# Routing of the last batch one block sooner with its exp as a power on GpSimd, wide closing additions, and closing transfers on two queues

## The chip, the cores and the metric

The kernel runs on one NeuronCore of a Trainium2 chip. Its engines are TensorE (PE, matmul; PEld is its weight load), VectorE (DVE), ScalarE (ACT), GpSimd (POOL) and SyncE (SP), each with its own instruction stream; streams meet through semaphores, and DMA transfers are issued from an engine's stream. The metric is the device time of one execution, in microseconds (us), median of three runs.

## What is computed

One transformer block on four batches of 512 tokens of width 128: layer norm with modulation, causal attention with 16 heads, a gated residual; then again a layer norm with modulation, a mixture of 16 experts of which each token takes four, and a gated residual.

```python
h = _layernorm(x) * (1 + ca) + sa
x = x + ga * attention(h)              # q, k with rotary embedding, causal softmax, 16 heads of 64, wo
h = _layernorm(x) * (1 + cb) + sb
x = x + gb * ffn(h)
# ffn:
logits = -dist2(x, keys) + x @ rw.T + rb
topv, topi = jax.lax.top_k(logits, 4)
w = softmax(topv)
hidden = gelu(einsum('bld,efd->blef', x, w1) + b1)     # 16 experts, F = 512
exp_out = einsum('blef,edf->bled', hidden, w2) + b2
fused = sum(w[..., None] * take_along_axis(exp_out, topi[..., None], axis=2), axis=2)
```

## The kernel before

**Attention** runs over 32 units (batch by batch, eight pairs of heads each), with four steps per unit, one for each 128 queries; the engines work staggered by a few steps. On ACT `exps` (L777) turns the scores of a step into probabilities and `evacuate` (L784, L786) takes their transposes out of PSUM for the next matmul. At an odd step `exps` stands ahead of `evacuate`, at an even one behind it.

**Mixture of experts.** Tokens are not multiplied by all experts: each of a token's four rows is scattered by POOL (`send`, L1445, an indirect DMA from `hb_words` to `xg` in DRAM) to a region of its expert, and PE works on 79 blocks of 128 such rows. Blocks 0 to 16 hold batches 0 and 1, 17 to 32 batch 2, 33 to 78 batch 3 (the batches are numbered from 0, so batch 3 is the last). For each block J:

- SP loads the tile of rows (`load_tile`, L405 to L410) eleven buffers round. It reads the page from a table in SBUF, waits until the block eleven back has freed the buffer (`pair_here`, set by DVE's L1260, and `tr_mm`), and at blocks 17 and 33 also until the batch's scatter has landed (L405). Ahead of tile 33, and behind tile 32, it issues 16 fills (`fill`, L414 and L415) that clear the ends of batch 3's regions in `xg`, and `load_tile(33)` waits for them too (L407).
- PE does 12 matmuls `pair` (L459 to L461), two transposes of the tile after next (L649), one matmul L675 and eight matmuls L678 for block J-2. That is 23 a block.
- ACT does `gelu` (L828), the output rows of J-2 (L848) and, at even J, `take_turned` (L838); DVE copies the block's expert (`place_expert`, L1252 to L1263) and does `take_turned` at odd J.
- POOL scatters the weighted output rows to `yk` (`give`, L1457).

**Routing of the last batch** lies between these blocks, as jobs that the loops place by the number of the block: `TAIL` says at which block PE (and ACT) do a job, and a list of `if J == ...` does the same in DVE's loop. The steps depend on each other: `wo` (attention's output matmul, summed by DVE L1058) -> POOL `add_attention` (L1424, L1426) -> DVE `statistics` -> POOL `rsqrt` (L1389, a power with exponent -0.5) -> DVE `normalise` -> POOL `scale_tokens` (L1431, L1433) -> PE and ACT `ln2` (L803, L804) -> ACT `row_round` (L808) -> POOL `rows_low` (L1437); and logits, `choose` (the four best), ACT `top_exps` (L812, the exp of 16 columns, at block 14), DVE `weights_of`, `ranks`, `slots_of`, `plan` (the table of blocks). POOL's order is fixed by its stream: eight sends of batch 2 stand between the steps named, the last four of them behind `rows_low(3)`; then six `give`, the 16 sends of batch 3, and the other 73 `give`.

**The end.** The 16 output tiles are summed in two halves of eight. SP loads the four rows of each token of a tile from `yk` (`load_rows`, L421 to L424; tiles 0 to 3 into `ot`, 4 to 7 into `pt_all`), first half while the last blocks run, second half when the last `give` has landed. DVE's `add_up` sums a tile in three operations (L1322 a reduction, L1323, L1324), four tiles of the first half at blocks 71, 73, 75 and 77, then nine more; POOL sums the last three (L1465 to L1468). SP stores all tiles (`store_tile`, L433), and the program ends at L112.

## Time and profile before

| | |
|---|---|
| median of 3 runs | 667.42 us (666.16 to 668.58) |
| profiled execution, its own time | 669.76 us |
| its span in the profile | 668.0 us |
| PE busy | 589.3 us, 88% |
| DVE / ACT / POOL busy | 69% / 62% / 58% |
| attention ends on PE | about 451 us |
| blocks 33 to 78 | 541 to 643 us |
| last sums, stores and end | 643 to 668 us |

The profile is one execution; the chain of waits follows the work that ended last back to what released it, the timeline of an engine gives its operations in order with the idle time before each, and the windows give the busy time of each engine and the granted TensorE clock of a stretch. A start plus a duration is an end.

### The profile page before, as it was taken

How to read it: one execution, taken by the hardware profiler on the slowest of the kernel's cores; microseconds unless marked ns; L12 is line 12 of the kernel's file. 1: busy time of each engine (PE TensorE's matmuls, PEld its weight loads, DVE VectorE, ACT ScalarE, POOL GpSimd, SP SyncE). 2: the span in 40 equal slices, each digit the busy share in tenths (PEclk: the TensorE clock that was granted, in tenths of full speed). 3: DMA queues.
4: the chain of work that ended last, by engine and by line, in shares of the span. 5: the costliest groups of instructions: out<-in, count | busy, mean ns of one | idle time of the engine just before them, and what ended most of it. 6: DMA issues, size and time to landing. Idle time of an engine off the chain costs nothing. (4 is left out here: it accounts for less than half of the span.)

```text
span 668.0 us, 15477 instructions
## 1 busy us (share of the span) xinstructions
PE 589.3 (88%) x4980; PEld 398.4 (60%) x4980; DVE 463.8 (69%) x1078; ACT 412.4 (62%) x1239; POOL 390.2 (58%) x414
## 2 busy tenths in 40 slices
PE   5689999999899999899989989979986999999940
PEld 4245565565456456446445645647875989999830
DVE  5486886775766977855897675975867656665764
ACT  3476666675664676764567566555664677777630
POOL 0756454557742477965456788514664777765433
PEclk9899999999999999998999989999989899999985
DMA  7122232232211222122121222221023334323333
GB/s 247 64 89 99 80 110 93 81 114 89 80 62 49 78 81 72 58 74 79 43 89 64 74 84 73 70 64 55 22 61 103 119 105 117 97 89 114 121 94 107
DMA packets 41682, 57.82 MB, mean 87 GB/s; under 512 B 8323, under 2 KB 23955, under 8 KB 41347
## 3 DMA queue, kind: packets, MB, share of 16 engines
q1 hardware_dynamic: 36002, 46.41, 21.8%
q0 software_dynamic: 5600, 10.43, 4.4%
q8 instruction: 41, 0.67, 0.5%
q14 instruction: 39, 0.31, 0.2%
HBM read 28.56 MB, written 16.56 MB: 68 GB/s over the span
## 5 line engine op out<-in xcount | busy, mean ns | idle before, releaser
L777 ACT ACTIVATE p_sb<-pair,row_max 128x128 f32<-128x128 f32 (+3 forms) x256 | 132.7, 527 | 53.3 <-DVE row_max L996 52.8
L996 DVE TENSOR_REDUCE row_max<-pair 128x2 f32<-128x256 f32 (+3 forms) x128 | 104.8, 819 | 47.7 <-PE pair L609 46.9
L1400 POOL TENSOR_TENSOR qk<-raw,rot_s 128x512 f32<-128x512 f32 x64 | 82.7, 1291 | 84.1 <-PE pair L609 64.5
L1395 POOL TENSOR_TENSOR raw<-raw,rope 128x512 f32<-128x512 f32 x64 | 86.5, 1352 | 61.9 <-DMA rot_s<-raw 61.4
L606 PE MATMUL pair<-qk 64*128 64x384 f32 (+3 forms) x512 | 106.4, 493 | 6.7 <-DVE vo L979 5.0
L621 PE MATMUL turned<-ident,p_sb 128*128 128x128 f32 x640 | 97.7, 284 | 11.1 <-ACT pt_all L784 5.5
L1457 POOL DMA_INDIRECT yk<-vo,row_of x79 | 81.8, 1036 | 41.3 <-issue 16.3
L621 PEld LDWEIGHTS turned<-ident,p_sb 128*128 128x128 f32 x640 | 73.1, 143 | 35.5 <-ACT p_sb L777 18.4
L828 ACT ACTIVATE qk<-pair,raw 128x128 f32<-128x128 f32 x212 | 60.6, 369 | 32.9 <-PE pair L461 32.9
L1445 POOL DMA_INDIRECT xg<-hb_words,slot x64 | 65.3, 1021 | 23.0 <-issue 13.6
L637 PE MATMUL bank<-pt_all,vo 128*64 128x256 f32 (+3 forms) x512 | 76.1, 439 | 1.9 <-issue 1.9
L737 ACT ACTIVATE raw<-bank,bqk 128x512 f32<-128x512 f32 x64 | 44.1, 689 | 47.2 <-PE bank L461 43.9
L970 DVE TENSOR_TENSOR rot_s<-rot_s,rope 128x512 f32<-128x512 f32 x64 | 63.2, 987 | 11.8 <-DMA rot_s<-raw 11.5
L1004 DVE COPY pt_all<-turned 128x256 f32<-128x256 f32 (+2 forms) x96 | 51.6, 538 | 20.8 <-PE turned L621 20.4
L637 PEld LDWEIGHTS bank<-pt_all,vo 128*64 128x64 f32 x512 | 35.4, 137 | 43.7 <-issue 36.1
L606 PEld LDWEIGHTS pair<-qk 64*128 64x128 f32 x512 | 39.6, 189 | 31.1 <-issue 28.6
L777 ACT ACTIVATION_READ_ACCUMULATOR p_sb<-pair,row_max 128x1 f32 x256 | 52.1, 204 | 0.0
L786 ACT ACTIVATE pt_all<-turned 128x256 f32<-128x256 f32 (+2 forms) x96 | 46.9, 489 | 4.9 <-PE turned L621 4.8
L609 PEld LDWEIGHTS pair<-future_b,ident_b 128*128 128x128 bf16 x256 | 14.6, 97 | 57.9 <-issue 54.1
L678 PE MATMUL turned<-rot_s,qk 128*128 128x128 f32 x320 | 47.2, 292 | 0.0
L678 PE MATMUL turned<-p_sb,qk 128*128 128x128 f32 x312 | 46.1, 292 | 0.0
L459 PE MATMUL pair<-vo,raw 128*128 128x128 f16 x212 | 39.0, 222 | 4.1 <-DVE p_sb L1258 3.2
(235 smaller groups left out, 1205.0 us busy)
## 6 DMA issues: line engine op xcount, KB each, us to landing
rot_s<-raw SPq DMA_DIRECT2D x128, 128.0 KB, 2.0
vo<-xg SPq DMA_DIRECT2D x79, 80.0 KB, 1.9
fw<-in_w SPq DMA_DIRECT2D x16, 258.0 KB, 2.9
stage<-in_w SPq DMA_DIRECT2D x16, 256.0 KB
xg<-in_dummies SPq DMA_DIRECT2D x7, 480.0 KB, 4.5
ot<-yk SPq DMA_DIRECT2D x8, 256.0 KB, 4.2
pt_all<-yk SPq DMA_DIRECT2D x8, 256.0 KB, 5.1
xg<-in_blank SPq DMA_DIRECT2D x16, 80.0 KB
```

The lines of the kernel that those rows point to most:

```text
L606: mm(pair[i % 2][:, a, 0:n], qk[rows, u % 2, 0, i * 128:(i + 1) * 128], qk[rows, u % 2, 1, 0:n], start=True, stop=False, skip_group_check= ...
L621: last = nc.tensor.transpose(bank[2 + a][:, j * 128:(j + 1) * 128], p_sb[i][a][:, j * 128:(j + 1) * 128], ident[:, :])
L637: last = mm(bank[1][a * 64:a * 64 + 64, j * 128:S], vo[b % 2][:, hp, j, a * 64:a * 64 + 64], pt_sb[a][:, 4 * j:3 * j + QT, :], start=j == ...
L678: last = mm(dst, g_f32[J % GR][:, cols], w2_now[J % W2R][:, cols], start=False, stop=f == FT - 1)
L777: A(p_sb[i][a][:, 0:n], pair[i % 2][:, a, 0:n], ACT.Exp, bias=row_max[u % 2][:, k:k + 1], scale=-1.0, accum_out=row_sum[u % 2][:, k:k + 1] ...
L828: A(g_f32[J % GR][:, cols], bank[4 + J % 2][:, cols], ACT.Gelu, bias=b1_now[J % W1R][:, f:f + 1], scale=1.0 / WS).then_inc(gelu_done, 1)
L970: v.tensor_tensor(rot_s[m][:, :], rot_s[m][:, :], rope[:, 1, :], ALU.mult).then_inc(sin_done, 1)
L996: v.tensor_reduce(row_max[u % 2][:, 2 * i:2 * i + 2], pair[i % 2][:, :, 0:(i + 1) * 128], axis=AX.X, op=ALU.min).then_inc(maxed, 1)
L1395: g.tensor_tensor(raw[m][:, :], raw[m][:, :], rope[:, 0, :], ALU.mult).then_inc(cos_done, 1)
L1400: g.tensor_tensor(qk[:, u % 2, m, :], raw[m][:, :], rot_s[m][:, :], ALU.add).then_inc(rot_sum, 1)
L1445: g.indirect_dma_start(out=xg, out_offset=bass.IndirectOffsetOnAxis(ap=slot[:, b, tile, k:k + 1], axis=0), in_=hb_words[:, b, tile * (ROW ...
L1457: g.indirect_dma_start(out=yk, out_offset=bass.IndirectOffsetOnAxis(ap=row_of[:, J:J + 1], axis=0), in_=y_sb[J % YR], in_offset=None).then ...
```

## The change

Four things are done.

**Jobs sooner.** `TAIL` and DVE's list move the last batch's `wo`, its layer norm, logits, choice and weights by one block ahead, ranks and the slots by one or less, and the plan of its blocks and the last table to later ones (20, 21 and 23 instead of 19, 20 and 21; 26 instead of 22). `row_round` stands at block 10 instead of 11. In attention's last unit `evacuate` stands ahead of `exps` at odd steps as well.

**exp as a power.** `top_exps` of the last batch, with the activation table that ACT loads for it and the one that it loads back, goes away. POOL raises e to 16 columns instead (`last_exps`: a memset, then one power of 128x16), between the last four sends of batch 2 and the first `give`.

**Wide additions.** POOL's three sums and DVE's reductions go away. DVE sums several tiles by four plain additions or multiplications: four tiles at block 73, four after the last block, then of the second half two, two and four.

**Two queues.** In the second half SP loads tiles 0 to 3 and stores 0 to 5, and ACT's queue loads 4 to 7 and stores 6 and 7.

```diff
-TAIL = {2: ("n", UNITS - 1), 4: ("wo", B - 1, 1), 6: ("table", 1), 11: ("ln2", B - 1), 13: ("logit", B - 1),
-        16: ("count", B - 1), 21: ("table", 2)}
+TAIL = {2: ("n", UNITS - 1), 3: ("wo", B - 1, 1), 5: ("table", 1), 10: ("ln2", B - 1), 12: ("logit", B - 1),
+        15: ("count", B - 1), 25: ("table", 2)}
 SENDS = {B - 2: [n for n in range(2 * HP + 1)], B - 1: [0, 1, 2, 3, 4, 6, 7, 9, 10, 12, 13, 15, 16, 16, 16, 16, 18]}
 SENDS_LATER = [2, 8, 10, 12, 16]
 GIVEN_FIRST = 6
-ADD_UP = [71, 73, 75, 77]
-BY_POOL = 3
-LAST_ORDER = [0, 5, 1, 2, 6, 3, 7, 4]
+FIRST_SUM = 73
+SUMS = [[(0, 4), (4, 8)], [(0, 2), (2, 4), (4, 8)]]
...
+        def y_tiles(n, end_n):
+
+            part = (ot_all, pt_flat)[n // QT][:, n % QT * TOPK * E:(n % QT + end_n - n) * TOPK * E]
+            return part.rearrange("p (n k e) -> p n k e", k=TOPK, e=E)
...
+        def rows_given(engine, half):
+
+            for s in range(YR):
+                engine.wait_ge(given[s], 16 * len(range(s, (FIRST_HALF, BLOCKS)[half], YR)))
+
+        def load_rows(engine, half, n):
+
+            if half:
+                engine.wait_ge(fin[0], n // QT + 1)
+            rows = slice((half * 2 * QT + n) * 512, (half * 2 * QT + n + 1) * 512)
+            engine.dma_start(y_tiles(n, n + 1).squeeze(1), yk[rows, :].rearrange("(p k) e -> p k e", k=TOPK)).then_inc(picked[n], 16)
+
+        def store_tile(engine, half, n, done):
+
+            t = half * 2 * QT + n
+            engine.wait_ge(fin[half], [n < end_n for _, end_n in SUMS[half]].index(True) + 1)
+            engine.dma_start(out[t * 128:(t + 1) * 128, :], x_tok[:, t, :]).then_inc(done, 16)
...
                 load_tile(J)
             sp.wait_ge(mid_free, JOB_DONE[("wo", B - 1, 1)])
+            rows_given(sp, 0)
             for n in range(2 * QT):
-                load_rows(0, n)
+                load_rows(sp, 0, n)
             for n in range(2 * QT):
-                store_tile(0, n)
-            for n in LAST_ORDER:
-                load_rows(1, n)
-            for n in LAST_ORDER:
-                store_tile(1, n)
-            sp.wait_ge(stored, 16 * B * QT)
+                store_tile(sp, 0, n, stored)
+            rows_given(sp, 1)
+            for n in range(QT):
+                load_rows(sp, 1, n)
+            for n in range(QT + 2):
+                store_tile(sp, 1, n, stored)
+            sp.wait_ge(stored, 16 * (4 * QT - 2))
+            sp.wait_ge(stored_act, 16 * 2)
...
-                if i % 2 and u < UNITS:
+                first = i % 2 == 1 and u < UNITS - 1
+                if first:
                     exps(u, i)
                 if 0 <= g - LAG < STEPS:
                     evacuate(g - LAG)
-                if i % 2 == 0 and u < UNITS:
+                if not first and u < UNITS:
                     exps(u, i)
...
-                if J == 11:
+                if J == 10:
                     row_round(B - 1)
-                if J == 14:
-                    top_exps(B - 1)
+            rows_given(act, 1)
+            for n in range(QT, 2 * QT):
+                load_rows(act, 1, n)
+            for n in range(QT + 2, 2 * QT):
+                store_tile(act, 1, n, stored_act)
...
-                    dve.wait_ge(top_exp, b + 1)
+                    if b < B - 1:
+                        dve.wait_ge(top_exp, b + 1)
+                    else:
+                        dve.wait_ge(top_exp_last, 1)
...
-            def add_up(half, n):
-
-                t = half * 2 * QT + n
+            def add_up(half, n, end_n):
+
+                t, many = half * 2 * QT + n, end_n - n
                 dve.wait_ge(gates_kept, 2)
-                dve.wait_ge(picked[n], 16 * (half + 1))
-                total = mid[:, n % 4 * E:(n % 4 + 1) * E]
-                step(v.tensor_reduce(total, y_sel[n].rearrange("p k e -> p e k"), axis=AX.X, op=ALU.add))
-                step(v.tensor_tensor(total, total, gate_b[:, t // QT, :], ALU.mult))
-                v.tensor_tensor(x_tok[:, t, :], x_tok[:, t, :], total, ALU.add).then_inc(fin[half], 1)
+                for tile in range(n, end_n):
+                    dve.wait_ge(picked[tile], 16 * (half + 1))
+                rows = y_tiles(n, end_n)
+                total = mid[:, 0:many * E].rearrange("p (n e) -> p n e", n=many)
+                gate = gate_b[:, t // QT, :].unsqueeze(1).broadcast_to([128, many, E])
+                step(v.tensor_tensor(rows[:, :, 0:2, :], rows[:, :, 0:2, :], rows[:, :, 2:4, :], ALU.add))
+                step(v.tensor_tensor(total, rows[:, :, 0, :], rows[:, :, 1, :], ALU.add))
+                step(v.tensor_tensor(total, total, gate, ALU.mult))
+                v.tensor_tensor(x_tok[:, t:t + many, :], x_tok[:, t:t + many, :], total, ALU.add).then_inc(fin[half], 1)
 
             for J in range(2, BLOCKS + 1):
                 if J < BLOCKS:
                 last = B - 1
                 if J == 3:
                     job_on_dve(TAIL[2])
-                if J == 5:
-                    job_on_dve(TAIL[4])
+                if J == 4:
+                    job_on_dve(TAIL[3])
+                if J == 6:
+                    take_table(1)
                 if J == 7:
-                    take_table(1)
-                if J == 8:
                     dve.wait_ge(added, B)
                     statistics(last)
-                if J == 9:
+                if J == 8:
                     normalise(2, last)
-                if J == 14:
+                if J == 13:
                     take_logits(last)
                     choose(last, 0)
-                if J == 15:
+                if J == 14:
                     choose(last, 1)
                     choose(last, 2)
+                if J == 15:
+                    choose(last, 3)
                 if J == 16:
-                    choose(last, 3)
                     weights_of(last, 0)
+                    ranks(last)
                 if J == 17:
-                    ranks(last)
                     weights_of(last, 1)
+                    weights_of(last, 2)
                 if J == 18:
-                    weights_of(last, 2)
                     slots_of(last, 0)
-                if J == 19:
                     slots_of(last, 1)
-                    plan(2, 0)
-                if J == 20:
-                    plan(2, 1)
-                if J == 21:
-                    plan(2, 2)
-                if J == 22:
+                if 20 <= J < 24 and J != 22:
+                    plan(2, (0, 1, 1, 2)[J - 20])
+                if J == 26:
                     take_table(2)
-                if J in ADD_UP:
-                    add_up(0, ADD_UP.index(J))
-            for n in range(len(ADD_UP), 2 * QT):
-                add_up(0, n)
-            for n in range(2 * QT - BY_POOL):
-                add_up(1, n)
+                if J == FIRST_SUM:
+                    add_up(0, *SUMS[0][0])
+            add_up(0, *SUMS[0][1])
+            for some in SUMS[1]:
+                add_up(1, *some)
...
+            def last_exps():
+
+                step(g.memset(base_e[:, :], math.e))
+                pool.wait_ge(shifted, B)
+                powers = w4[:, B - 1, :, :].rearrange("p t k -> p (t k)")
+                g.tensor_tensor(powers, base_e[:, :], powers, ALU.pow).then_inc(top_exp_last, 1)
...
             sends(B - 2, range(*SENDS_LATER[3:5]))
+            last_exps()
             for J in range(GIVEN_FIRST):
                 give(J)
             sends(B - 1, range(QT * TOPK))
             for J in range(GIVEN_FIRST, BLOCKS):
                 give(J)
-            for n in range(2 * QT - BY_POOL, 2 * QT):
-                add_up(n)
```

Three places show how the instructions stand. In the rows, the operation's output stands left of the arrow and its inputs right of it, then the shape and how often it stands in a row.

ACT at the end of attention, from the last steps of the last unit on: `p_sb` are probabilities (`exps`), `pt_all` their transposes taken out of PSUM (`evacuate`), `ot` attention's result. Before:

```order
L795 ACTIVATE ot<-bank 128x512
L777 ACTIVATE p_sb,row_sum<-pair,row_max 128x256 x2
L786 ACTIVATE pt_all<-turned 128x3x128
L786 ACTIVATE pt_all<-turned 128x4x128
L777 ACTIVATE p_sb,row_sum<-pair,row_max 128x384 x2
L777 ACTIVATE p_sb,row_sum<-pair,row_max 128x512 x2
L784 ACTIVATE pt_all<-turned 128x2x128
L786 ACTIVATE pt_all<-turned 128x2x128
```

And now:

```order
L803 ACTIVATE ot<-bank 128x512
L794 ACTIVATE pt_all<-turned 128x3x128
L785 ACTIVATE p_sb,row_sum<-pair,row_max 128x256 x2
L794 ACTIVATE pt_all<-turned 128x4x128
L785 ACTIVATE p_sb,row_sum<-pair,row_max 128x384 x2
L792 ACTIVATE pt_all<-turned 128x2x128
L785 ACTIVATE p_sb,row_sum<-pair,row_max 128x512 x2
L794 ACTIVATE pt_all<-turned 128x2x128
```

The last `evacuate` of two tiles, L784 (now L792), moved ahead of the last pair of 512-wide `exps`, and the one of three tiles ahead of the 256-wide pair.

ACT around blocks 9 to 11, with the buffers' numbers: `qk` is the gelu's output of a block, of which the expert's buffer (`raw0`, `raw1`, `stage`) gives the bias, `vo1` the output rows, `tmp` and `mid` the last batch's rows out of PSUM (`ln2`), `hb_words` their rounded form. Before:

```order
L828 ACTIVATE qk<-pair0,raw1 128x128 x4
L838 ACTIVATE vo0<-pair1 128x256
L848 ACTIVATE vo1<-turned,pair_of 128x128
L803 ACTIVATE tmp<-bank0 128x512
L804 ACTIVATE mid<-bank0 128x512
L828 ACTIVATE qk<-pair0,stage 128x128 x4
L848 ACTIVATE vo1<-turned,pair_of 128x128
L808 ACTIVATE hb_words<-tmp 128x4x128
```

And now:

```order
L836 ACTIVATE qk<-pair0,raw0 128x128 x4
L856 ACTIVATE vo1<-turned,pair_of 128x128
L811 ACTIVATE tmp<-bank0 128x512
L812 ACTIVATE mid<-bank0 128x512
L836 ACTIVATE qk<-pair0,raw1 128x128 x4
L846 ACTIVATE vo0<-pair1 128x256
L856 ACTIVATE vo1<-turned,pair_of 128x128
L816 ACTIVATE hb_words<-tmp 128x4x128
```

`ln2` and the rounding behind it moved one block ahead, from the two sides of the block with `stage` to those of the block with `raw1` before it.

POOL from `rows_low` of the last batch to the end of its stream: `xg` are sends, `yk` gives. Before:

```order
L1437 TENSOR_TENSOR hb_words<-tmp,hb_words 128x4x128
L1445 DMA xg<-hb_words,slot 40704x160 x4
L1457 DMA yk<-vo,row_of 16128x128 x6
L1445 DMA xg<-hb_words,slot 40704x160 x16
L1457 DMA yk<-vo,row_of 16128x128 x73
L1465 TENSOR_TENSOR tmp<-pt_all 128x256
L1466 TENSOR_TENSOR tmp<-tmp 128x128
L1467 TENSOR_TENSOR tmp<-tmp,gate_b 128x128
L1468 TENSOR_TENSOR x_tok<-x_tok,tmp 128x128
```

And now:

```order
L1452 TENSOR_TENSOR hb_words<-tmp,hb_words 128x4x128
L1460 DMA xg<-hb_words,slot 40704x160 x4
L1477 MEMSET base_e 128x16
L1480 TENSOR_TENSOR w<-base_e,w 128x16
L1472 DMA yk<-vo,row_of 16128x128 x6
L1460 DMA xg<-hb_words,slot 40704x160 x16
L1472 DMA yk<-vo,row_of 16128x128 x73
L113 UNCONDITIONAL_BRANCH
```

The memset and the power came in ahead of the first six `give`, and the sums at the end (four rows, three times over) are gone, so that the last `give` is followed by the end of the program alone.

## Rows read from the trace of the kernel before

**Rows 1.** Windows: start:end, length, busy per engine (instructions), PE clock granted, DMA share, GB/s.
```profile
492.00:520.00 28.00, 18.86 (x187) 16.34 (x185) 18.83 (x82) 15.26 (x47) 15.52 (x16) 0.90 0.35 99
541.00:625.00 84.00, 83.47 (x945) 75.75 (x945) 50.42 (x164) 64.42 (x223) 57.30 (x55) 1.00 0.39 116
625.00:643.00 18.00, 16.37 (x163) 14.03 (x161) 15.69 (x42) 11.51 (x40) 8.17 (x9) 1.00 0.15 46
```
**Rows 2.** SP's waits, 450 to 668 us: total, times, longest.
```profile
SPq L408 <- DMA xg<-hb_words,slot: 30.6, 1, 30.6
```
**Rows 3.** POOL's timeline: start us, us, operation, [idle before it <- releaser].
```profile
486.94 1.16 POOL L1437 TENSOR_TENSOR hb_words<-tmp,hb_words 128x512 f16<-128x512 f32 x1 [4.60 <-ACT hb_words L808]
...
492.10 1.00 POOL L1445 DMA_INDIRECT xg<-hb_words,slot  x1 [0.30 <-issue]
...
509.16 0.96 POOL L1445 DMA_INDIRECT xg<-hb_words,slot  x1 [8.10 <-DVE slot L1138]
```
**Rows 4.** ACT's timeline, last attention unit and block 11, columns as in Rows 3.
```profile
447.65 0.69 ACT L777 ACTIVATE p_sb<-pair,row_max 128x512 f32<-128x512 f32 x1 [2.77 <-DVE row_max L996]
...
486.24 0.62 ACT L808 ACTIVATE hb_words<-tmp 128x512 f16<-128x512 f32 x1
```
**Rows 5.** SP's timeline: issue of the load of tile 17.
```profile
495.20 0.34 SPq L410 DMA_DIRECT2D vo<-xg  x1
```
**Rows 6.** Chain of waits, 505 to 546 us: start us, us, what.
```profile
513.38 0.34 SPq L410
...
534.64 4.09 DMA xg<-in_blank
...
539.59 1.85 DMA vo<-xg
```
**Rows 7.** PE's timeline, the two waits around this stretch, columns as in Rows 3.
```profile
449.51 0.87 PE L621 MATMUL turned<-ident,p_sb 128*128 128x128 f32 x4 [2.46 <-ACT pt_all L784]
...
541.49 0.28 PE L649 MATMUL pair<-ident_h,vo 128*128 128x128 f16 x2 [1.41 <-DMA vo<-xg]
```
**Rows 8.** Chain of waits, 641 to 668 us: issues and landing of loads, last sum.
```profile
647.65 0.42 SPq L424
...
648.12 4.30 DMA ot<-yk
...
659.48 0.29 DVE x_tok L1324
```
**Rows 9.** Source line 112, end of the program: durations ns, start us.
```profile
L112 POOLq DRAIN  x1: 9655/9655/9655, 658.1 to 658.1; - x1
...
L112 SPq DRAIN  x1: 7/7/7, 661.5 to 661.5; - x1
```
**Rows 10.** Windows around two of PE's idle times, columns as in Rows 1.
```profile
494.40:497.60 3.20, 0.00 (x0) 0.00 (x0) 2.17 (x9) 3.16 (x6) 2.31 (x3) 0.99 0.25 73
497.60:501.00 3.40, 3.39 (x25) 3.02 (x26) 1.21 (x4) 0.89 (x4) 2.79 (x3) 0.51 0.46 129
506.90:508.40 1.50, 0.00 (x0) 0.00 (x0) 1.40 (x6) 0.38 (x2) 0.00 (x0) 1.00 0.31 77
508.50:511.60 3.10, 2.14 (x23) 1.77 (x23) 2.10 (x11) 1.51 (x5) 1.93 (x2) 1.00 0.31 88
```
**Rows 11.** Source line 1389, the powers on POOL: min/median/max ns, first to last start.
```profile
L1389 POOL TENSOR_TENSOR rstd<-var_e,half x8: 1026/1048/1351, 5.7 to 476.1; 128x4 f32<-128x4 f32 x8
```
**Rows 12.** DVE's timeline: row numbers of blocks 16 and 21 taken.
```profile
496.11 0.15 DVE L1260 COPY pair_of<-vo 128x2 f32 x1
...
511.54 0.15 DVE L1260 COPY pair_of<-vo 128x2 f32 x1
```
**Rows 13.** Lines by form, 460 to 668 us: count, busy us, mean ns, idle before.
```profile
L1058 DVE TENSOR_TENSOR mid<-bank,mid 128x512 f32<-128x512 f32 x1 | 0.7, 692 | 2.4 <-PE bank L563 2.4
...
L1114 DVE TENSOR_TENSOR tmp<-onehot,num 128x256 f32<-128x256 f32 x1 | 0.4, 419 | 0.0
```
**Rows 14.** The page's DMA issues: KB each, median us from issue to landing.
```profile
pt_all<-yk SPq DMA_DIRECT2D x8, 256.0 KB, 5.1
```

More of the change, by code:

```diff
@@ L1 @@
+import math
 import concourse.bass as bass
@@ L228, in adaln_block @@
         found = sb("found", [128, 2])
+        base_e = sb("base_e", [128, QT * TOPK])
         slot_f = sb("slot_f", [128, QT, TOPK])
@@ L302, in adaln_block @@
         picked = [sem(f"picked{n}") for n in range(2 * QT)]
-        fin, fin_pool, stored = [sem(f"fin{g}") for g in range(2)], sem("fin_pool"), sem("stored")
+        fin, stored, stored_act, top_exp_last = [sem(f"fin{g}") for g in range(2)], sem("stored"), sem("stored_act"), sem("top_exp_last")
         def copies_by_dve(steps):
@@ L415, in fill @@
                 sp.dma_start(xg[ds(row, 128), :], blank).then_inc(filled, 16)
-            def load_rows(half, n):
-                if n == LAST_ORDER[0]:
-                    for s in range(YR):
-                        sp.wait_ge(given[s], 16 * len(range(s, (FIRST_HALF, BLOCKS)[half], YR)))
-                if half:
-                    sp.wait_ge(fin[0], n + 1)
-                sp.dma_start(y_sel[n], yk[(half * 2 * QT + n) * 512:(half * 2 * QT + n + 1) * 512, :].rearrange("(p k) e -> p k e", k=TOPK)).then_inc(picked[n], 16)
-            def store_tile(g, n):
-                t = g * 2 * QT + n
-                if g and n >= 2 * QT - BY_POOL:
-                    sp.wait_ge(fin_pool, n - 2 * QT + BY_POOL + 1)
-                else:
-                    sp.wait_ge(fin[g], n + 1)
-                sp.dma_start(out[t * 128:(t + 1) * 128, :], x_tok[:, t, :]).then_inc(stored, 16)
             for J in range(BLOCKS):
@@ L1458, in give @@
                                      in_=y_sb[J % YR], in_offset=None).then_inc(given[J % YR], 16)
-            def add_up(n):
-                t = 2 * QT + n
-                total, two = tmp[:, 0, 0:E], tmp[:, 1, 0:2 * E].rearrange("p (k e) -> p k e", k=2)
-                pool.wait_ge(picked[n], 32)
-                step(g.tensor_tensor(two, y_sel[n][:, 0:2, :], y_sel[n][:, 2:4, :], ALU.add))
-                step(g.tensor_tensor(total, two[:, 0, :], two[:, 1, :], ALU.add))
-                step(g.tensor_tensor(total, total, gate_b[:, t // QT, :], ALU.mult))
-                g.tensor_tensor(x_tok[:, t, :], x_tok[:, t, :], total, ALU.add).then_inc(fin_pool, 1)
+            def last_exps():
[3 more added lines that the diff above has]
+                g.tensor_tensor(powers, base_e[:, :], powers, ALU.pow).then_inc(top_exp_last, 1)
             rsqrt(1, 0)
```

2 lines of the change are left out of this document (removed).

## The prediction, made before the changed kernel ran

> **What bounds the kernel now.** I read the windows first, to see in which stretch an engine is full. From 541 to 625 us PE is: 83.47 of 84 us busy at a granted clock of 1.00 [rows 1]. With 23 matmuls to a block its 945 make 41.1 blocks, 2.03 us each. The change takes nothing from a block there, so it can win only ahead of block 33 and behind block 78. From 492 to 520 us PE works 18.86 of 28 us, from 625 to 643 it works 16.37 of 18 [rows 1].
>
> Next I asked what lets block 33 start, and followed SP, which loads the tiles. SP waits 30.6 us in one piece for the scatter of batch 2 [rows 2], whose last send starts at 492.10 on POOL [rows 3]. That send stands behind `rows_low`, which waited 4.60 us for ACT's rounding [rows 3], issued at 486.24 [rows 4]. When the scatter has landed, SP loads tile 17 at 495.20 [rows 5], tile 32 at 513.38 and the last of the 16 fills at 534.64; the fills land 4.09 later, tile 33 is loaded at 539.59 and needs 1.85 [rows 6], and PE takes it at 541.49 after 1.41 idle [rows 7]. From the issue of tile 17 to that of tile 32 SP needs 18.2 us, 1.21 a tile, and from there to the last fill 21.3 us, 1.33 a fill. So 47 us of SP's own pace lie between the last send and tile 33, and PE's other idle times between blocks 17 and 33 disappear in the last wait: a microsecond that PE saves there, PE waits longer at block 33. What counts is when the last send of batch 2 goes out.
>
> At the end I read the chain and the last line of the program: the last sum ends at 659.48 + 0.29 = 659.77 [rows 8], SP's end marker, the DRAIN, runs at 661.5, but POOL's runs from 658.1 for 9.655 us [rows 9], to 667.7 of a span of 668.0. The last 6.2 us are POOL's alone.
>
> **The change part by part.** The profiled execution took 669.76 us with a span of 668.0; I make the sum against that span, and take its difference off the median of 667.42.
>
> *Jobs sooner: -2.0.* `row_round` stands one block ahead on ACT, and PE, DVE and POOL do each step before it a block sooner too, so that its inputs are there. The four sends are tied to `rows_low`, so they go out a block sooner, which is 2.03. It is -0.5 if the steps on POOL (the sends between them hold their places) take up most of it, and -2.9 if the block skipped is one of the longer ones around 500 us, where PE works two thirds of the time [rows 1]. I take -2.0. Where DVE's routing now crowds, in blocks 13 to 18, its delay is inside the stretch that SP paces; the uncovered price is in the second rival. Ranks, slots and plan are wanted only by batch 3's sends, the fills and tile 33; POOL waits 8.10 for the slots at 509.16 [rows 3], and these sends then run until some 530, against fills that are issued until 534.64, so a microsecond there costs nothing.
>
> *`evacuate` ahead of `exps`: -1.5.* In the last unit ACT first waits 2.77 for a maximum, then does two exps from 447.65 on [rows 4], and only then takes the transposes for which PE has stood idle 2.46, to 449.51 [rows 7]. The transposes were there when the idle began. Ahead of the exps, they come out before 447.65, two exps of 0.69 sooner: 1.4 to 1.5 of the 2.46. The bounds are 0 (the exps then come as much later and the next step waits for them) and -2.4 (all of the idle). All later work starts sooner by it, the four sends too.
>
> *Clock: +1.5.* Tile 33 comes 3.5 sooner by the two terms above, and PE's wait for it changes with what PE does ahead of it. The loads and fills go on at SP's pace, while blocks 17 to 32 have their routing work spread thinner (the plan is two blocks later, the table loads on ACT are gone), so that PE is done with them sooner. I put the wait at some 3 us in place of 1.41. What the rows show of such a wait: after 3.20 us idle the next 3.40 us ran at 0.51, that is near the lower of the two levels, 1.2 GHz of 2.4; after 1.50 idle the next 3.10 ran at 1.00 [rows 10]. 3.40 at half rate cost 1.7. So 0 or 1.7; I take 1.5, as nearer to the row with the long wait.
>
> *exp as a power: 0.* Removed are one activation and two table loads on ACT, in the stretch that SP paces. Added on POOL are a memset and a power of 16 columns. The trace has powers of 4 columns, 1.05 us [rows 11]; 16 take between 1.05 (the time is the call's) and 4.2 (it is the columns'), and I take 4.2. POOL can begin when the last send is issued, at 492.10 + 1.00 + 0.30 = 493.4, less one block 491.4 [rows 3]; DVE asks for the weights behind `place_expert(16)`, which ends at about 496.2 [rows 12]. Cover: 4.8 us. Behind it on POOL stand six gives and then batch 3's sends, which have 8.10 to spare [rows 3]. If the cover is gone, DVE waits, `place_expert` of the next blocks comes later, and SP with it.
>
> *Sums in the last blocks: -0.5.* Four sums of a tile, three operations each, stood in DVE's loop, now one sum of four tiles. DVE additions took 0.419 at 256 columns and 0.692 at 512 [rows 13]; drawn on in a straight line, 1024 columns are an estimated 1.24. Four tiles are 1.24 + 3 x 0.692 = 3.3, two tiles 0.692 + 3 x 0.419 = 1.95. PE idles 1.63 in that stretch [rows 1]: -1.5 if nearly all of it came from the four sums, +1.5 if the lump of 3.3, which is 1.3 longer than a block, holds up DVE's copies for the next one; -0.5 lies between, nearer to a gain since three of four places are cleared.
>
> *The tail: +0.7.* Issues stand 0.47 apart (647.65, 648.12), and the third load of the second half lands at 648.12 + 4.30 = 652.42 [rows 8]; the eighth is issued five times 0.47 later, at 650.5, and lands about 5.1 after that [rows 14], at 655.6, so a tile lands every 0.64. With two queues side by side, SP's fourth tile is the last but one, 655.0. From there a sum of two and a sum of four tiles: 655.0 + 1.95 + 3.3 = 660.3, against 659.77: +0.5, and +0.2 for a second store in a queue. Bounds: -1.5 (the last sum waits only for the last load) and +3.3 (all tiles land together late, and the sums follow one by one). The rest of the first half's sums, nine before in DVE's tail, end sooner and hold up no load.
>
> *POOL's sums gone: -6.2.* POOL's end marker began at 658.1, right behind its last addition, and lasted 9.655 [rows 9]. SP's took 7 ns at 661.5. The loads of the second half wait for the last give and are under way at 648.12 [rows 8], so POOL's last work now lies before that, and 9.655 from there is over by 657.8 at the latest, before SP's end. Then SP's last store sets the end. It is 0 if the marker follows something else (first rival).
> The Trainium skill, page "VectorE: DVE Perf Modes", section "The DRAIN you can't avoid", says that the drains of the closing code are about 12 ns, constant, on all engines. SP's row agrees with 7 ns; POOL's, with 9.655 us, does not, and the measurement decides; by the page, the 6.2 us would be due to something else that stays, and the time would be the first rival's.
>
> **Sum:** -2.0 - 1.5 + 1.5 - 0.5 + 0.7 - 6.2 = -8.0. Span 660.0, median 667.4 - 8.0 = 659.4.
>
> **The rivals.**
> *First: the wait at the end stays.* POOL's long marker appears once, so nothing shows that its length counts from POOL's last instruction. If it ends a fixed time behind the last store or the last work of any engine, 6.2 us remain: 659.4 + 6.2 = 665.6. For it: POOL's own transfers had landed before the loads at 648.12 [rows 8], 10 us ahead of the marker, so none that was outstanding explains 9.655. Against: it starts within the last addition, and no other engine has it.
>
> *Second: the earlier jobs do not reach block 33.* Tile 32 may only be loaded when block 21 has read its row numbers, at 511.54 + 0.15 [rows 12]; SP issued it at 513.38 [rows 6], and as a tile takes SP 1.21 in all, it came to that wait between 512.2 and 513.4: 0.5 to 1.7 to spare, less than the 2.0. If DVE's crowded blocks come no sooner, SP runs into that wait and the 2.0 is lost: 661.4.
>
> *Third: two queues bring the rows sooner.* If the eight loads landed as the queues double, the tail would be DVE's alone and end 2.2 sooner: 657.2. For it: issues stand 0.47 apart and landings 0.64. Against: the landings are the wider of the two, so issue is not what limits.
> The Trainium skill, "Trainium Kernel Development and Optimization", section "Key Constraints", says that transfers of all queues run on the same 16 engines and that several issuers save only issue time; by it the third rival does not occur.
>
> *Fourth, slower: the power on POOL.* Its length is bounded only by a straight line from one width. Past 4.8 us each further microsecond holds DVE in block 16, then the loads of the tiles behind, and block 33 one for one. It decides at about 15 us, where 10 are lost; at 20 us the time would be 659.4 + 15.2 = 674.6. Against: that is over 1 us a column, where four took 1.05 together.
>
> **How the numbers follow.** Chances: forecast 0.60, first rival 0.20, second 0.11, third 0.05, fourth 0.04. The forecast's own spread is 2 to 3 us by the bounds above. 656.5 to 666.2 holds the forecast, the second and third rival and most of the first. This kernel's measurement tells 0.3%, 2.0 us, from no change. Below 665.4 lie the forecast, the second and third rivals and some two fifths of the first: 0.84. Within 2.0 us lies the rest of the first: 0.12. Slower: 0.04.
>
> **What would show it.** The step of POOL's marker: in the new trace it starts before 648 and ends before SP's. Jobs sooner: the last send of batch 2 starts at about 488.6 and block 33 at about 538, after a PE wait over 2 us and with a stretch at half clock. The power: one operation of 1 to 5 us, DVE not idle for it. The tail: last sum 17 us after the last give has landed or less, tiles still 0.64 apart. Wrong would it be above all if the marker's end moves with SP's, or if tile 32 or the fills wait for something other than SP's own pace.

## The result, and the profile after

The changed kernel takes 661.65 us (median of 7 runs, 660.21 to 667.35) where the kernel before takes 667.42; the ratio over all runs, which is not the quotient of the two medians, is 0.9918, with an interval of 0.989 to 0.9947, so 3.5 to 7.3 us less. Forecast were 659.4 us, 8.0 less, with a range of 656.5 to 666.2.

The execution that was profiled took 667.35 us with a span of 665.5, the longest of the seven: it was 3.2 us behind the kernel before when the last attention unit began, in code that the change does not touch. Of the changed kernel there is a second profile, from the first experiment, with a span of 656.6. To compare, I count times from the last reduction `row_max` of attention on DVE, which stands at the same place in the program in all. It begins anywhere between 441.26 and 449.56 us in the thirteen profiles, so the way up to it scatters by 8 us. These are its rows, of before, of the first and of the second profile after (start us, us, operation):

```profile
446.39 1.22 DVE L996 TENSOR_REDUCE row_max<-pair 128x2 f32<-128x1024 f32 x1
```
```profile
449.56 1.22 DVE L1008 TENSOR_REDUCE row_max<-pair 128x2 f32<-128x1024 f32 x1
```
```profile
442.66 1.22 DVE L1008 TENSOR_REDUCE row_max<-pair 128x2 f32<-128x1024 f32 x1
```

The rows of the first profile after that answer to [rows 3] and [rows 7]: POOL's last send of batch 2 and the power behind it, and PE's wait for tile 33.

```profile
494.58 0.96 POOL L1460 DMA_INDIRECT xg<-hb_words,slot  x1 [0.31 <-issue]
...
495.75 3.02 POOL L1480 TENSOR_TENSOR w<-base_e,w 128x16 f32<-128x16 f32 x1
```
```profile
543.45 0.40 PE L657 MATMUL pair<-ident_h,vo 128*128 128x128 f16 x2 [4.54 <-DMA vo<-xg]
```

And those of the second:

```profile
485.53 0.96 POOL L1460 DMA_INDIRECT xg<-hb_words,slot  x1 [0.30 <-issue]
```
```profile
534.50 0.29 PE L657 MATMUL pair<-ident_h,vo 128*128 128x128 f16 x2 [4.76 <-DMA vo<-xg]
```

The window behind that wait, of the first and of the second profile, columns as in [rows 1]: 3.5 us near the lower of the two clock levels, 1.2 GHz.

```profile
543.40:546.90 3.50, 3.45 (x23) 3.08 (x24) 0.67 (x2) 0.37 (x1) 2.58 (x4) 0.54 0.44 119
```
```profile
534.50:538.00 3.50, 3.50 (x23) 3.22 (x24) 0.82 (x4) 0.37 (x1) 2.59 (x4) 0.54 0.40 112
```

The end of the program in the first profile, answering [rows 9] (durations in ns, start us): POOL's marker starts at 646.4 and is over at 656.7, while others still work; SP's, at 665.3, is the last.

```profile
L113 POOLq DRAIN  x1: 10363/10363/10363, 646.4 to 646.4; - x1
...
L113 SPq DRAIN  x1: 7/7/7, 665.3 to 665.3; - x1
```

The chain of waits there, answering [rows 8]: the landing of SP's fourth tile, the first operation of the sum of two tiles, and three of the four operations of the sum of four.

```profile
651.04 6.20 DMA ot<-yk
...
657.37 0.70 DVE ot L1340
...
659.36 1.23 DVE pt_all L1340
...
660.61 0.70 DVE mid L1341
...
662.06 0.69 DVE x_tok L1343
```

The whole way in a table, in us behind that `row_max`, each a start in the trace less 446.39, 449.56, 442.66, and so on (worked out in ns, so a difference of the rows as printed can be 0.01 off). The last three columns are experiments that come below; "both" has the jobs as before and the fills on ACT.

| | before | after, 1st | after, 2nd | jobs as before | fills on ACT | both |
|---|---|---|---|---|---|---|
| last send of batch 2 | 45.71 | 45.03 | 42.87 | 44.02 | 44.82 | 44.20 |
| PE begins with tile 33 | 95.10 | 93.90 | 91.84 | 92.49 | 89.05 | 93.25 |
| first load of the second half | 200.89 | 200.17 | 198.29 | 197.32 | 193.87 | 198.08 |
| SP's end marker | 215.13 | 215.73 | 213.77 | 212.74 | 209.30 | 213.68 |
| end of the span | 221.57 | 215.95 | 213.99 | 212.96 | 209.52 | 213.90 |

From `row_max` to the end the first profile is 5.62 us shorter than before, the second 7.58. They differ by 2.2 us at the last send already, and the experiments ask why.

### The profile page after: what moved, and what is told of

It reads as the page before. It is cut to its first block and busy times, and to the rows that moved or that the text cites. A ratio compares the mean times of both kernels' runs of the same rounds, so it can differ in the third digit from the quotient of the medians.

```text
span 665.5 us, 15458 instructions
## 1 busy us (share of the span) xinstructions
PE 591.0 (89%) x4980; PEld 398.9 (60%) x4980; DVE 455.9 (69%) x1059; ACT 409.9 (62%) x1236; POOL 388.1 (58%) x404
## 5 line engine op out<-in xcount | busy, mean ns | idle before, releaser
L614 PE MATMUL pair<-qk 64*128 64x384 f32 (+3 forms) x512 | 107.9, 499 | 6.5 <-DVE vo L991 5.0
L1472 POOL DMA_INDIRECT yk<-vo,row_of x79 | 83.3, 1055 | 42.3 <-issue 17.8
```

The costliest lines, as they stand in the source:

```text
L614: mm(pair[i % 2][:, a, 0:n], qk[rows, u % 2, 0, i * 128:(i + 1) * 128], qk[rows, u % 2, 1, 0:n], start=True, stop=False, skip_group_check= ...
L1472: g.indirect_dma_start(out=yk, out_offset=bass.IndirectOffsetOnAxis(ap=row_of[:, J:J + 1], axis=0), in_=y_sb[J % YR], in_offset=None).then ...
```

## The experiments

The kernel before was run beside the experiments in three groups, with medians of 666.33 us (beside the changed kernel once more, the jobs as before, the marker and the smaller operations), 669.0 (the exp on ACT, four fills, PE kept busy, one queue) and 665.84 (the other three). So across groups the ratios to it compare, and not the times.

**The changed kernel once more.** No edit.

> The changed kernel once more, for a second profile. Its first profiled execution took 667.35 us, 5.7 above its own median, and in its trace 3.2 us are lost before the last attention unit, where nothing was changed. Theory A (the loss of the routing jobs is built in): the copy of DVE that stands behind POOL's scaling in block 9 and PE's idle time of about 2 us behind it come back in this profile, with the half-clock stretch behind that, and the time is 661 to 662 us. Theory B (that stall was that one execution's): the stall is under 1 us in this profile, and the last send of batch 2 starts about 3.5 us sooner than in the kernel before, counted from the start.

Measured: 660.78 us, ratio 0.9913 (0.9883 to 0.9943). The stall was not in this profile, and the last send came at 42.87 instead of 45.71: 2.84 sooner. So theory B holds for this execution, though with less than its 3.5. What made the difference shows on DVE, POOL and PE in blocks 8 to 10. First profile, in this order DVE, POOL, PE:

```profile
479.45 1.91 DVE L1275 COPY pair_of<-vo 128x2 f32 x1
...
481.48 0.42 DVE L1287 TENSOR_SCALAR vo<-pair 128x256 f16<-128x256 f32 x1
```
```profile
480.05 1.28 POOL L1446 TENSOR_TENSOR tmp<-tmp,scale_b 128x512 f32<-128x512 f32 x1
481.40 1.28 POOL L1448 TENSOR_TENSOR tmp<-tmp,shift_b 128x512 f32<-128x512 f32 x1
```
```profile
482.00 0.26 PE L467 MATMUL pair<-vo,raw 128*128 128x128 f16 x1 [2.08 <-issue]
```

A copy of two columns, 0.16 us elsewhere, takes 1.91 and ends when POOL's first scaling ends. (It starts 0.60 ahead of that scaling's recorded start, so what it waited for at first the rows do not show.) Behind it on DVE stands `take_turned` of block 9 (L1287), from which PE gets its input; PE idles 2.08 until it is through. Second profile, DVE and POOL:

```profile
472.84 0.42 DVE L1287 TENSOR_SCALAR vo<-pair 128x256 f16<-128x256 f32 x1
473.61 1.48 DVE L1270 COPY raw<-fw 128x516 f32 x1 [0.35 <-issue]
475.01 1.49 DVE L1273 COPY p_sb<-fw 128x512 f32 x1
```
```profile
473.51 1.28 POOL L1446 TENSOR_TENSOR tmp<-tmp,scale_b 128x512 f32<-128x512 f32 x1
474.87 1.34 POOL L1448 TENSOR_TENSOR tmp<-tmp,shift_b 128x512 f32<-128x512 f32 x1
```

Here POOL began a few tenths later in the block, `take_turned` had slipped through ahead of it, and the same two operations held up two weight copies for the next block instead. The Trainium skill, page "SBUF — State Buffer", section "SBUF: two separate sides", says that GpSimd and those operations of DVE that run in a two-port mode or read two inputs from SBUF (the latter against a GpSimd operation that reads SBUF) share one pair of ports as an exclusive lock, and that whichever starts first has it for its whole instruction while the other waits. The weight copies of the second profile agree, if they run in such a mode, which the profile does not tell: 1.48 and 1.49 us for 0.43 and 0.42. The power of POOL in the first profile, from 495.75 to 498.77, does not, as the copies of the same two lines ran beside it undisturbed:

```profile
496.80 0.43 DVE L1270 COPY raw<-fw 128x516 f32 x1 [0.82 <-DVE onehot L1094]
497.14 0.42 DVE L1273 COPY p_sb<-fw 128x512 f32 x1
```

Of the seven profiles with the moved jobs and this scaling, five have the stall of 2.1 us and two do not.

**Jobs at the blocks of the kernel before.** `TAIL`, DVE's list and `row_round` as before; all else as changed.

```diff
-                if J == 10:
+                if J == 11:
                     row_round(B - 1)
...
-                if J == 8:
+                if J == 9:
                     normalise(2, last)
...
```

> The changed kernel with the routing jobs of the last batch at the blocks of the kernel before; everything else as changed. Theory A (one block is gained, but about 2.5 us are lost in block 9, where POOL's scaling holds up DVE's copies ahead of an odd block's take_turned): the two cancel, the time is that of the changed kernel within 1 us, 660.6 to 662.6. Theory B (the prediction's step, the jobs bring 2.0 and other steps were sized wrong): 663.6 us, 2.0 above the changed kernel.

Measured: 659.99 us, 0.9895 (0.9848 to 0.9943). Not 2 us slower: theory B is out, and the moved jobs bring nothing that can be measured here. Theory A's time fits, its account only in part, as the profile without the stall gains nothing over this one either (213.99 against 212.96 in the table). PE's longest waits from 470 to 545 us in this kernel (total, times, longest):

```profile
PE pair L657 <- DMA vo<-xg: 3.8, 2, 3.2
PE bank L596 <- DVE found L1201: 3.2, 1, 3.2
```

Two waits of 3.2 us, for tile 17 and for the plan, which the changed kernel does not have; behind them the granted clock was 0.53 and 0.63 over the next 3.4 and 3.3 us. The wait for the plan is gone in the changed kernel because PE's last `table` job moved to a later block, 25 instead of 21, and not because a job came sooner; no run separates the jobs moved ahead from those moved back. In exchange PE waits just 0.66 for tile 33,

```profile
537.32 0.28 PE L657 MATMUL pair<-ident_h,vo 128*128 128x128 f16 x2 [0.66 <-DMA vo<-xg]
```

where it waits 4.54 and 4.76 in the changed kernel, and with no stretch at half clock behind it: from the begin of tile 33 to the first load of the second half it takes 104.83 us here, 106.27 and 106.45 there.

**The marker at the end.** One POOL instruction more, behind the last sum.

```diff
             for J in range(GIVEN_FIRST, BLOCKS):
                 give(J)
+            pool.wait_ge(fin[1], 3)
+            g.memset(base_e[:, :], 0.0)
```

> The changed kernel with one memset of 128x16 more on POOL at the very end, behind a wait for the last sum of DVE; it changes nothing that is read. Theory A (POOL's end marker counts some 10 us from POOL's last instruction): the marker begins at the last sum, which lies 2.7 us ahead of the end, and the time grows by 10.0 - 2.7 = 7.3 us, to about 669. Theory B (the marker ends by itself, whatever POOL did last): the time stays within 0.3 us of the changed kernel, 661.6.

Measured: 668.86 us, 8.1 above the second run of the changed kernel; against before 1.0028 (0.9998 to 1.0058). The end of the program:

```profile
L113 POOLq DRAIN  x1: 9277/9277/9277, 657.0 to 657.0; - x1
...
L113 SPq DRAIN  x1: 7/7/7, 659.5 to 659.5; - x1
```

Theory A. POOL's marker starts with POOL's last instruction, lasts 9.3 us here, and the kernel ends with it. A memset of 0.11 us gives the whole gain of the change back.

**Smaller operations against the stall.** The last batch's scaling on POOL tile by tile.

```diff
-                g.tensor_tensor(tok_f32, tok_f32, scale_b[:, b, :]..., ALU.mult).then_inc(tok_scaled, 1)
+                parts = range(QT) if b == B - 1 else [slice(0, QT)]
+                for part in parts:
...
+                    last = g.tensor_tensor(tok_f32[:, part, :], tok_f32[:, part, :], by, ALU.mult)
+                last.then_inc(tok_scaled, 1)
...
```

> The changed kernel with POOL's scaling of the last batch (two operations of 128x512) as eight of 128x128. Theory A (DVE's copy is held for as long as one POOL operation runs): the longest copy in blocks 8 to 10 falls from 1.9 to about 0.6 us, PE's idle time there from 2.1 to under 1 us with no stretch at half clock behind it, and the time falls by 1 to 2.5 us, to 659 to 660.6. Theory B (the hold lasts until POOL is through with all of them, or the copy waits for something else): the copy stays as long or gets longer, as eight operations take about 3.6 us instead of 2.6; the time is 661.6 to 662.6.

Measured: 662.89 us, 0.994 (0.9907 to 0.9972). No better; theory B. The first copy beside it still took 1.48 us, the scaling itself got longer, and PE waited 2.26 for its result:

```profile
476.64 1.88 POOL L1449 TENSOR_TENSOR tmp<-tmp,scale_b 128x128 f32<-128x128 f32 x4
478.60 2.19 POOL L1454 TENSOR_TENSOR tmp<-tmp,shift_b 128x128 f32<-128x128 f32 x4
```

**The exp on ACT.** `last_exps` off POOL, `top_exps` behind block 13 on ACT.

```diff
+                if J == 13:
+                    top_exps(B - 1)
...
-            last_exps()
```

> The changed kernel with the last batch's exp on ACT again (behind block 13, with its two table loads) and no power on POOL. Compared with the changed kernel, which so far takes 0.992 of the kernel before. Theory A (the prediction's step: the exp is hidden on either engine): from the last send of batch 2 to PE's block 33 nothing changes, 48 to 49 us, and the time is that of the changed kernel within 1 us, 660 to 662.6. Theory B (the power shortens the way, as ACT's table loads hold up the blocks that SP waits for): 1.5 us or more slower, 662.5 to 664.  Theory C (the power holds up the landing of the sends ahead of it, which came 3.5 to 3.9 us behind the last send's start in the changed kernel and 3.1 in the kernel before): the landing is back at 3.1 and the time 0.4 to 0.8 shorter.

Measured: 663.38 us, 0.9924 (0.99 to 0.9949), as the changed kernel with 0.9918 and 0.9913; in us it lies in theory B's range, but the kernel before was slower in this group too. From the last send to tile 33 on PE 48.5 us, against 48.9 and 49.0: theory A. The sends landed late without the power too (SP's load of tile 17 came 4.0 behind the last send, 3.9 and 3.5 in the two profiles after, 3.1 before), so theory C is out. It is 3.1 again in both runs with the jobs as before, so the 0.4 to 0.9 more go with the moved jobs; by what, stays open.

**Four fills on ACT.** SP issues 12, ACT one in each second block.

```diff
+FILLS_ACT = 4
...
-                    for e in range(NX):
-                        fill(e)
+                    for e in range(NX - FILLS_ACT):
+                        fill(sp, e)
...
+                if 20 <= J < 20 + 2 * FILLS_ACT and J % 2:
+                    fill(act, NX - 1 - (J - 21) // 2)
```

> The changed kernel with four of the 16 fills issued by ACT, one in every second block from 21 on, instead of SP. Theory A (SP's own pace sets block 33): SP needs four times 1.3 less, the load of tile 33 is issued about 5 us sooner counted from the load of tile 17, PE's wait of 4.5 to 4.8 us ahead of block 33 and the half-clock stretch behind it go, and the time falls by 4 to 6 us to some 656. Theory B (ACT, three quarters busy there, pays each fill with the same 1.3, and the blocks with it): PE reaches block 33 later by up to 5 us and the time stays within 1 us of the changed kernel or grows.

Measured: 656.14 us, 0.9817 (0.9782 to 0.9851): theory A, and faster than both kernels. SP's fills take 15.33 us instead of 20.47 in the first profile after, and from the load of tile 17 to that of tile 33 it is 38.2 us instead of 43.0. This profile has the stall in block 9 too:

```profile
511.00 15.33 SPq L335 DMA_DIRECT2D xg<-in_blank  x12
```

PE no longer waits for tile 33; it begins with it at 89.05 and the granted clock of the next 3.5 us is 1.00.

**Fills on ACT with the jobs as before.** The edits of the second experiment and of the one just told together.

> The changed kernel with four fills on ACT and the routing jobs of the last batch at the blocks of the kernel before: against the run with four fills on ACT alone (656.1 us, 0.982 of the kernel before) it undoes the moved jobs where SP no longer sets block 33. Theory A (the moved jobs save PE idle time between blocks 16 and 22, which SP's pace and the clock behind PE's wait took back): here it counts, and the run is 2 to 4 us slower than with four fills on ACT alone, 0.985 to 0.988 of the kernel before. Theory B (the moved jobs save nothing by themselves): as fast as with four fills on ACT alone, within 0.7 us, or faster.

Measured: 660.4 us, 0.9907 (0.9876 to 0.9938), against 0.9817 with the moved jobs: apart, and by more than expected: 0.9% is some 6 us, and the profiles are 4.4 apart. The nine runs spread from 654.12 to 662.79, and the profile is of the longest. Theory A. PE waits as in the kernel with the jobs as before,

```profile
PE bank L597 <- issue: 3.2, 1, 3.2
PE pair L658 <- DMA vo<-xg: 3.2, 1, 3.2
```

but no longer for tile 33, which it reaches at 93.25 by its own pace, 4.2 behind the run with the moved jobs. (The tile is loaded no sooner than with 16 fills on SP, 90.75 against 90.68 behind `row_max`, as ACT's last fill, placed by its block, is issued 3.35 ahead of it.) The same can be read without the fills, from when PE would have reached tile 33 without its wait: 91.8 with the jobs as before, 89.4 and 87.1 in the two profiles after, so 2.5 us sooner with the stall and 4.7 without. So the moved jobs do take some 4 us off PE's way to block 33. In the changed kernel they only make it wait there.

**PE kept busy in the wait.** Ahead of the wait for tile 33, 28 matmuls into a PSUM bank that nobody reads.

```diff
+                if J + 2 == FROM[2]:
+                    pe.wait_ge(mid_free, JOB_DONE[("table", 2)])
+                    warm(28)
                 if J + 2 < BLOCKS:
                     turn(J + 2)
```

> The changed kernel with 28 matmuls of 128x128 more on PE, of the identity into a PSUM bank that nobody reads, just ahead of the wait for tile 33. Theory A (PE's idle time of 4.5 to 4.8 us lowers the clock and costs 1.4 to 1.6 us in the blocks behind it): PE is busy in that wait, block 33 starts at the same time and runs at full clock, and the time falls by 1.4 to 1.6 us, to about 659.6. Theory B (the clock falls whatever PE does, or the matmuls end later than the tile lands): no change or up to 0.5 us longer, 661 to 661.7.

Measured: 663.46 us, 0.9923 (0.989 to 0.9955). No gain in the time, the second case of theory B, but the trace tells why. PE's timeline, and the window behind:

```profile
534.56 6.47 PE L664 MATMUL bank<-ident 128*128 128x128 f32 x56
540.87 0.28 PE L657 MATMUL pair<-ident_h,vo 128*128 128x128 f16 x2
```
```profile
540.90:544.40 3.50, 3.50 (x39) 3.14 (x37) 1.44 (x5) 1.61 (x6) 2.59 (x4) 1.00 0.43 120
```

The matmuls ran as 56 passes and took 6.47 us, 1.4 more than there was to wait: tile 33 begins at 93.21, in the second profile after at 91.84. But behind it the clock stays at 1.00, and from the begin of tile 33 to the first load of the second half it takes 104.84, not 106.45. The 1.6 us of the clock are shown; that they can be gained in the time is not, as a shorter filling was not tried.

**One queue.** All loads and stores of the second half on SP.

```diff
-            for n in range(QT):
+            for n in range(2 * QT):
                 load_rows(sp, 1, n)
...
```

> The changed kernel with all loads and stores of the second half on SP's queue, tiles in the order 0 to 7. Theory A (the queues share what limits the loads, the prediction's step): the eight loads take as long in all, SP's first four tiles land sooner, at 2 to 3 us behind their issue, so that the first two sums are out of the way before the last tile lands; the last sum ends up to 1 us sooner, the last stores stand three or four in one queue, 0.5 us later: within 0.7 us of the changed kernel. Theory B (two queues shorten the loads): 1.5 to 2.2 us longer than the changed kernel.

Measured: 662.67 us, 0.9895 (0.9857 to 0.9932): theory A. The last landing and the last sum of this kernel in the chain of waits:

```profile
648.40 5.51 DMA pt_all<-yk
...
654.03 1.24 DVE pt_all L1334
```

From the first load to the last sum 12.25 us, 13.02 with two queues; the stores behind 3.18 against 2.54. Two queues give the stores what they take from the sums.

**The scaling on DVE, alone and with the fills.** Two operations of 0.69 us behind `normalise`, none on POOL.

```diff
                 last.then_inc((ln_xn, tok_norm)[ln - 1], 1)
+                if (ln, b) == (2, B - 1):
+                    ...
+                    v.tensor_tensor(tok_f32, tok_f32, scale_b[:, b, :]..., ALU.mult).then_inc(tok_scaled, 1)
+                    ...
+                    v.tensor_tensor(tok_f32, tok_f32, shift_b[:, b, :]..., ALU.add).then_inc(tok_ready, 1)
...
-            scale_tokens(B - 1)
```

> The changed kernel with the last batch's scaling (two operations of 128x512) on DVE behind its normalisation instead of on POOL. Theory A (POOL's operations on 128x512 hold up DVE's copies in block 9, by 2 us of PE's time in five of seven profiles of this arrangement): no copy of DVE in blocks 8 to 10 is longer than 0.7 us, PE never waits 2 us there, DVE pays 2 x 0.69 = 1.4 instead, rows_low starts 1 to 2 us sooner than in the profiles with the stall, and the time is 1 to 2 us under the changed kernel, 0.989 of the kernel before. Theory B (DVE's own 1.4 us delay the next expert as much): the same time as the changed kernel, 0.992.

> The changed kernel with both: four fills on ACT and the last batch's scaling on DVE. Theory A (the stall in block 9 and SP's fills are independent, and with the fills off SP nothing takes the stall's 2 us back): 2 us under the run with four fills on ACT alone, 0.979 of the kernel before, some 654 us. Theory B (the scaling costs DVE as much as the stall): 0.982, as with four fills on ACT alone.

Measured: 662.05 us, 0.9944 (0.9918 to 0.997), which leaves theory A's 0.989 outside, and with the fills 654.6 us, 0.9849 (0.9811 to 0.9888), not told apart from the fills alone (0.9817); theory A's 0.979 lies outside. Theory B in both: no copy is held in block 9, but DVE's own work takes the hold's place, and PE waits as long (the row is of the run without the fills):

```profile
475.23 0.22 PE L467 MATMUL pair<-vo,raw 128*128 128x128 f16 x1 [2.00 <-DVE rot_s L1280]
```

## Why the prediction was right, and where it was not

*POOL's sums gone, -6.2: right.* From SP's marker to the end 6.44 us before, 0.22 after. The rival that the marker ends by itself is refuted by the memset. The sentence that the prediction took from the Trainium skill ("VectorE: DVE Perf Modes", section "The DRAIN you can't avoid") puts the drains of the runtime's own code at start and end at about 12 ns on all engines; if POOL's closing drain is one of them, it does not hold there: 9.3 to 10.4 us in every profile.

*`evacuate` first, -1.5: right.* PE's wait for these transposes, 2.46 in [rows 7], is 0.56 in the first profile after:

```profile
450.79 0.63 PE L629 MATMUL turned<-ident,p_sb 128*128 128x128 f32 x4 [0.56 <-ACT pt_all L792]
```

From `row_max` to the 3120th matmul of PE's stream, in block 2, ahead of which nothing else of the change stands, it is 12.90 us before and 11.41 after, in ten of the twelve profiles. In the other two, those of the marker and of the scaling on DVE, it is 13.03 and 12.99; the granted clock was about 0.8 over some 8 us there, and the 1.5 was lost.

*exp as a power, 0: right.* It took 3.02 us where 1.05 to 4.2 were given, and DVE asked 2.1 us after its end. (It asks in block 16, as before: of the weights only the third part came a block sooner, not all of them as the section on the change says.)

*Clock, +1.5: right.* From the begin of tile 33 to the first load of the second half it takes 106.27 and 106.45 in the two profiles, against 104.83 with the jobs as before, where the clock did not fall: 1.44 and 1.62. The expected wait of 3 us was 4.5 and 4.8.

*Sums in the last blocks, -0.5: -0.96.* The same stretch took 105.79 us before, at full clock too, and takes 104.83 now without the clock's part. Up to tile 73 the two agree within 0.01 us.

*The tail, +0.7: +1.3.* The sums are as worked out: 12.49 us from the first load to the last sum before, 13.02 after, +0.5 as forecast, with 1.23 us for 1024 columns. The stores were the mis-sized term: +0.2 was put there, 1.75 became 2.54: four tiles become ready at one instant where one did before, and with all of them in one queue it was 3.18.

*Jobs sooner, -2.0: the step that failed.* Taken as the last send of batch 2, less the 1.49 of `evacuate`, it was -1.35 in the profile without the stall, inside the step's bounds of -0.5 to -2.9, and +0.8 in that with it, outside. The step argued that every instruction stands a block sooner, and that delays in the crowded blocks 13 to 18 would be covered by SP's pace. The delay came in block 9, ahead of that cover. POOL's scaling holds up DVE's copies in the kernel before as well, but there in an even block, where ACT does `take_turned`, and PE idled 1.1; a block sooner it meets an odd one, where DVE does. The rows of before, of DVE, POOL and PE:

```profile
479.21 2.00 DVE L1258 COPY p_sb<-fw 128x512 f32 x1
```
```profile
479.63 1.29 POOL L1431 TENSOR_TENSOR tmp<-tmp,scale_b 128x512 f32<-128x512 f32 x1
```
```profile
481.27 0.23 PE L459 MATMUL pair<-vo,raw 128*128 128x128 f16 x1 [1.09 <-DVE p_sb L1258]
```

That the collision costs time is shown; that moving the scaling out of POOL's way gives it back is not, as both attempts paid the same elsewhere.

With this term the sums close. First profile: tile 33 -1.20, clock +1.44, last blocks -0.96, tail +1.32, end -6.22, together -5.62. Second: -3.26 + 1.62 - 0.96 + 1.24 - 6.22 = -7.58. The tile's -1.20 is +0.81 for the jobs, -1.49 for `evacuate` and -0.52 between the last send and tile 33 (-0.42 in the second profile), which the prediction took as unchanged. It called the 47 us there SP's own pace, but 8 of them are two landings: that of the sends, 3.10 before and 3.92 in the first profile after, and that of the fills up to the load of tile 33, 4.95 before and 3.32. The timed runs, -5.5 by the ratio, lie near the first profile, and the stall of the first is in five of seven.

The second rival, that the earlier jobs do not reach block 33, was right in its outcome and wrong in its mechanism, so that its 661.4 lies so near the measured 661.65 is luck. It named SP's wait for block 21; what happened is that PE was done sooner with blocks 17 to 32 and then waited for SP. The prediction's reading that a microsecond saved there only lengthens the wait at block 33 is what the two runs with fills on ACT show; it should have asked what that makes of the moved jobs as a whole. Set against the jobs as before, moving them gains 0.65 us at tile 33 in the profile without the stall, loses 1.4 in the other, and pays 1.4 to 1.6 for the clock in both. The third rival, two queues, is refuted by the single queue; the fourth, a power that takes 15 us, by the 3.02.

Open is why the fills land sooner in every changed kernel (3.0 to 3.7 us from the last issue to the load of tile 33, 4.95 before); no experiment changed that.

## What to carry to other kernels

Find out which queue sets a date before moving work towards it: here the moved jobs were worth some 4 us only after four DMA issues had left the queue that paced block 33. When a loop alternates work between engines, a job that moves by one turn meets other neighbours, so look at which engine feeds the next one in that turn. And see that the engine with the longest end marker is not the one that works last.

## What the runs showed of the hardware

GpSimd's end marker takes its 9.3 to 10.4 us from GpSimd's last instruction, whether that lies 19 us or 2.5 us ahead of SP's marker, while SP's takes 7 ns. Copies on DVE that take 0.16 to 0.43 us took up to 2.0 beside a GpSimd operation on 128x512, and 0.43 and 0.42 beside a GpSimd power of 3.0 us on 128x16.

After a PE wait of 4.5 to 4.8 us the next 3.5 us ran near 1.2 GHz (granted 0.54); with PE kept busy through the same wait they ran at 2.4 GHz (1.00).
